# Attention with four float32 groups a unit, denominators set beside numerators, and the projection and output halves inside the runs of scores

**Trace summary.** One profiled execution on the slowest core, in us unless ns is written; L12 is line 12 of the kernel. 1 busy time (PEld: TensorE's weight loads), 2 busy tenths in 40 slices (PEclk: granted clock), 3 DMA queues, 4 the chain that ended last, 5 costly groups with the idle time before them and its releaser, 6 DMA issues. The chain is left out here.

```text
span 1998.4 us, 27812 instructions
## 1 busy us (share of the span) xinstructions
PE 1887.1 (94%) x9512; PEld 1382.3 (69%) x9513; DVE 982.0 (49%) x1605; ACT 735.2 (37%) x1432; POOL 665.2 (33%) x500
## 2 busy tenths in 40 slices
PE   4999999999999859799999999989999999999999
PEld 2444444445444347698988999968788888888887
DVE  3677777777777438432333323245523233333333
ACT  1566667666666622343333433331001010101010
POOL 3576776767775616311111111111101001010100
PEclk7899999999999969999999999989999999999999
DMA  6786767676765063433333232253503021211111
GB/s 123 113 134 102 116 100 131 102 116 99 134 91 76 22 217 108 152 117 117 117 117 117 73 119 77 79 184 90 170 31 95 22 84 31 73 42 63 42 43 42
DMA packets 117636, 193.89 MB, mean 97 GB/s; under 512 B 11856, under 2 KB 43600, under 8 KB 117552
## 3 DMA queue, kind: packets, MB, share of 16 engines
q1 hardware_dynamic: 106912, 157.93, 35.3%
q0 software_dynamic: 10640, 34.87, 6.0%
HBM read 99.40 MB, written 42.21 MB: 71 GB/s over the span
## 5 line engine op out<-in xcount | busy, mean ns | idle before, releaser
L382 DVE TENSOR_REDUCE maxcol<-ps_m 128x1 f32<-128x512 f32 x512 | 342.5, 684 | 180.4 <-PE ps_m L525 173.4
L321 ACT ACTIVATE e<-ps_e 128x512 f32<-128x512 f32 x512 | 297.4, 596 | 191.1 <-PE ps_e L520 190.3
L126 POOL TENSOR_TENSOR e<-e 128x2048 f32<-128x2048 f32 x64 | 225.1, 3517 | 99.1 <-ACT e L321 99.1
L1416 ACT ACTIVATE s_silu<-s_ps_g 128x512 f32<-128x512 f32 x77 | 46.0, 598 | 560.9 <-PE s_ps_g L1539 560.9
L1384 POOL DMA_INDIRECT s_chosen<-routed,s_slot_now x64 | 63.4, 991 | 565.8 <-DVE s_total L1470 555.2
L520 PE MATMUL ps_e<-qside,kside 98*128 98x512 f32 x512 | 241.8, 475 | 9.2 <-ACT e L321 7.4
L1495 DVE TENSOR_TENSOR s_h_f<-s_silu,s_ps_u 128x512 f32<-128x512 f32 x77 | 53.0, 688 | 394.2 <-PE s_ps_u L1539 365.8
L520 PEld LDWEIGHTS ps_e<-qside,kside 98*128 98x128 f32 x512 | 96.4, 189 | 213.1 <-ACT e L321 175.4
L525 PE MATMUL ps_m<-kside,qside 97*128 97x512 f32 x512 | 215.3, 424 | 17.7 <-DMA qside<-row_mask 14.2
L1054 DVE TENSOR_TENSOR e_h_lo<-e_ps_h,e_h_hi 128x256 fp32r<-128x256 f32 (+1 forms) x136 | 41.9, 350 | 222.3 <-ACT e_h_hi L869 222.3
L1551 PE MATMUL s_ps_y<-s_d_hi,s_h_hi 128*128 128x512 f32 x352 | 137.8, 392 | 2.5 <-DVE s_h_lo L1452 1.9
(11 more groups left out here) (241 smaller groups left out, 3919.3 us busy)
## 6 DMA issues: line engine op xcount, KB each, us to landing
routed<-keep_y SPq DMA_DIRECT2D x68, 256.0 KB, 2.0
kside<-q_hi SPq DMA_DIRECT2D x64, 256.0 KB
qside<-qm_hi SPq DMA_DIRECT2D x64, 256.0 KB
x_f<-in_x SPq DMA_DIRECT2D x16, 512.0 KB, 4.0
kside<-q_lo SPq DMA_DIRECT2D x32, 256.0 KB
qside<-qm_lo SPq DMA_DIRECT2D x32, 256.0 KB
attn<-xo SPq DMA_DIRECT2D x32, 256.0 KB, 3.9
keep_rows<-attn SPq DMA_DIRECT2D x8, 1024.0 KB, 5.6
```

The lines of the kernel that those rows point to most:

```text
L126: eng.tensor_tensor(into, into, e[k + 1][:, heads, :], ALU.add).then_inc(done, 1)
L321: act.activation(e[kb][:, g, :], ps_e[g % 2][:, :], ACT.Exp, scale=SCALE).then_inc(e_done, 1)
L382: dve.reduce_max(maxcol[par][:, g * KB + kb:g * KB + kb + 1], ps_m[g % 2][:, :], AX.X).then_inc(max_done, 1)
```

**Starting point.**

| what | us |
| --- | --- |
| median of 3 runs | 1990.24 (1988.9 to 1992.98) |
| profiled execution, its own time | 2000.18 |
| span in the profile | 1998.4 |
| TensorE matmuls busy in the span | 1887.1 (94%) |
| VectorE, ScalarE, GpSimd busy in the span | 982.0, 735.2, 665.2 |
| TensorE busy in 600 to 660 us, and in 660 to 720 us | 58.99 and 44.57 |

**Computes.**

```python
# x (16, 256, 512), mask (16, 512), Wq and Wo (256, 256), 8 heads of 32; dense float32
xt = jnp.transpose(x, (0, 2, 1))
q = xt @ Wq.T
qh = q.reshape(B, T, NH, dk).transpose(0, 2, 1, 3)
scores = scale * jnp.einsum('bhqd,bhkd->bhqk', qh, qh)      # keys are the queries
cmask = mask[:, None, None, :]
rmask = mask[:, None, :, None]
logits = (scores * cmask + (1.0 - cmask) * NEG) * rmask
attn = jax.nn.softmax(logits, axis=-1)
ctx = jnp.einsum('bhqk,bhkd->bhqd', attn, qh)                # values are the queries too
ctx = ctx.transpose(0, 2, 1, 3).reshape(B, T, D)
out = ctx @ Wo.T
hidden = jnp.transpose(out, (0, 2, 1))                       # (16, 256, 512)
# then a router over 8 experts (top 2), the experts, a shared expert, and
# x + moe_out + shared_out * shared_gate
```

**Modification.** It gathers the plain float32 matmuls of a unit in one group at the second turn (`g` = 1) of each key block. Denominators, which stood alone at `g` = 3 of blocks 1 and 3, stand in the groups of blocks 0 and 1 of the next unit, ahead of or behind the numerators. Projection goes to the last turn of block 0 and the output matmuls to the last turn of block 2, one half of a batch's rows a unit in place of both in an odd unit; the transposes of output rows follow the same way, half a batch a unit. Values are turned and copied one unit earlier, into a fifth buffer. The copies of ScalarE, the reciprocals and a half addition of VectorE and the subtraction `x_lo` of GpSimd move to fit. Attention can take one unit's step more at its end.

```diff
--- before
+++ after
@@ -23,6 +23,7 @@
...
+    INVERT = {(2, 1): (0, 1), (2, 3): (2,), (3, 1): (3,)}
     def sb(name, shape, dt):
...
@@ -56,7 +57,8 @@
...
-    v = [sb(f"v{n}", [P, KB, HG, DK], f32) for n in range(RING)]
+    VALUES = RING + 1
+    v = [sb(f"v{n}", [P, KB, HG, DK], f32) for n in range(VALUES)]
...
@@ -116,6 +118,14 @@
...
+    def batches(u):
+        odd = u % 2
+        return odd, (u - 4 - odd) // 2, (u - 4 + odd) // 2
+    def a_batch(b):
+        return 0 <= b < NB
     def add_pair(eng, u, pair, heads, done):
...
@@ -175,13 +185,12 @@
             if n % 2 == 1:
                 if known(i, n, 7):
...
-                if known(i, n, -3, hi=NU):
-                    for half in range(KT):
-                        b = 2 * i + (n - 3) // 2
-                        upto(sp, o_done, KT * b + half + 1)
-                        sp.dma_start(attn[bass.ds(b * D + half * P, P), :], xo[half][:, :]).then_inc(stored[half], 16)
-        run_units(step, -4, 4)
+            half, b = 1 - n % 2, (u - 4 + n % 2) // 2
+            if 0 <= b < NB:
+                upto(sp, o_done, KT * b + half + 1)
+                sp.dma_start(attn[bass.ds(b * D + half * P, P), :], xo[half][:, :]).then_inc(stored[half], 16)
+        run_units(step, -4, 5)
         for half in range(KT):
...
@@ -213,6 +222,11 @@
...
+            if n % 2 == 1 and known(i, n, 5):
+                w = 2 * i + (n + 5) // 2
+                bp = (n + 5) // 2 % 2
+                pool.wait_ge(xhi_done, w + 1)
+                pool.tensor_tensor(x_lo[:], x_f[bp][:], x_hi[:], ALU.subtract).then_inc(x_split, 1)
             if known(i, n):
...
             if known(i, n, 4):
@@ -227,11 +241,6 @@
...
-            if n % 2 == 1 and known(i, n, 5):
-                w = 2 * i + (n + 5) // 2
-                bp = (n + 5) // 2 % 2
-                pool.wait_ge(xhi_done, w + 1)
-                pool.tensor_tensor(x_lo[:], x_f[bp][:], x_hi[:], ALU.subtract).then_inc(x_split, 1)
...
@@ -266,11 +275,11 @@
...
         def copy_values(i, n):
-            w, slot = RING * i + n + 3, (n + 3) % RING
+            w = RING * i + n + 4
...
-            upto(act, num_mm, KB * (w - RING + 1))
-            act.activation(v[slot][:].rearrange("p k g d -> p k d g"),
+            upto(act, num_mm, KB * (w - VALUES + 1))
+            act.activation(v[w % VALUES][:].rearrange("p k g d -> p k d g"),
...
         def copy_q(i, n, high):
@@ -284,22 +293,19 @@
...
+        def copy_out_rows(b, half):
...
+        def copy_turned_rows(b, half):
...
+        def copy_partial(b):
...
@@ -321,7 +327,7 @@
...
         def step(i, n):
-            even, odd = n % 2 == 0, n % 2 == 1
+            odd, turned, projected = batches(RING * i + n)
             if isinstance(i, int) and RING * i + n == 0:
...
@@ -334,22 +340,22 @@
                 for g in range(HG):
                     if known(i, n):
...
+                    if (kb, g) == (0, 1) and known(i, n, 1):
+                        copy_maxima(i, n)
+                    if (kb, g) == (0, 1) and known(i, n, -2):
...
+                    if kb == 1 and g < 2 and known(i, n, 4):
+                        copy_q(i, n, g)
+                    if (kb, g) == (1, 2) and odd and known(i, n, 5):
+                        x_high(i, n)
+                    if (kb, g) == (1, 3) and a_batch(turned):
+                        copy_turned_rows(turned, odd)
+                    if (kb, g) == (2, 2) and odd and a_batch(turned):
+                        copy_partial(turned)
+                    if (kb, g) == (3, 0) and a_batch(projected):
+                        copy_out_rows(projected, 1 - odd)
+                    if (kb, g) == (3, 1) and known(i, n, 4):
                         copy_values(i, n)
...
@@ -380,15 +386,16 @@
                         if kb == 0 and g == 0:
...
-                    if g == 1 and kb == 1 and known(i, n, -1):
+                    if g == 1 and kb == 0 and known(i, n, -1):
...
-                    if g % 2 == 1 and kb >= 2 and known(i, n, -1):
-                        at, par = 2 * (kb - 2) + g // 2, (n - 1) % 2
-                        c = slice(at * T // PARTS, (at + 1) * T // PARTS)
+                    if (kb, g) in INVERT and known(i, n, -1):
+                        par = (n - 1) % 2
...
-                        dve.reciprocal(den[par][:, c], den[par][:, c]).then_inc(over_done, 1)
-                if kb == 3 and n % 2 == 0 and known(i, n, -4, hi=NU):
-                    b = 2 * i + (n - 4) // 2
+                        for at in INVERT[kb, g]:
+                            c = slice(at * T // PARTS, (at + 1) * T // PARTS)
+                            dve.reciprocal(den[par][:, c], den[par][:, c]).then_inc(over_done, 1)
+                odd, b, _ = batches(u)
+                if kb == 3 and odd and a_batch(b):
...
@@ -415,7 +422,7 @@
...
             for g in range(HG):
-                last = nc.tensor.matmul(ps_num[g * DK:(g + 1) * DK, :], v[n % RING][:, kb, g, :], e[kb][:, g, :],
+                last = nc.tensor.matmul(ps_num[g * DK:(g + 1) * DK, :], v[u % VALUES][:, kb, g, :], e[kb][:, g, :],
...
@@ -434,7 +441,7 @@
         def turn_values(i, n):
-            w, par = RING * i + n + 3, (n + 3) % 2
+            w, par = RING * i + n + 4, n % 2
...
             for k in range(KB):
...
@@ -450,56 +457,84 @@
         def turn_maxima(i, n):
...
+            u = RING * i + n
+            odd, turned, projected = batches(u)
+            upto(pe, max_done, (u + 2) * KB * HG)
+            if odd:
+                upto(pe, o_done, KT * (turned + 1))
...
+                upto(pe, o_done, KT * turned + 1)
+                upto(pe, lg_done, turned)
...
+        def turn_rows(u, b, half):
+            upto(pe, o_done, KT * b + half + 1)
+            upto(pe, lg_done, b)
+            if u + 1 < NU:
+                pe.wait_ge(mt_done, u + 2)
...
             for k in range(KB):
...
+        def partial_logits(b):
...
             for k in range(KB):
...
+        def logits(u, b):
+            pe.wait_ge(partial_done, b + 1)
+            if a_batch(b + 1):
+                pe.wait_ge(o_done, KT * (b + 1) + 1)
             for half in range(KT):
...
+        def out_rows(u, b, half):
...
+            if u + 1 < NU:
+                pe.wait_ge(mt_done, u + 2)
+            if half:
+                pe.wait_ge(xt_done, KT * b + 1)
+            else:
+                upto(pe, partial_done, b)
+            upto(pe, lg_done, b - 1 + half)
...
+            s = b % 2 * UPB
...
+        def fp32_group(i, n, kb, before):
+            u = RING * i + n
+            odd, turned, projected = batches(u)
+            if kb == 0 and known(i, n, -1):
+                denominators(u - 1, 0)
+            if before:
+                numerators(*before)
+            if kb == 0 and known(i, n, 1):
+                turn_maxima(i, n)
+            if kb == 1 and known(i, n, -1):
+                denominators(u - 1, 1)
+            if kb == 1 and a_batch(turned):
+                turn_rows(u, turned, odd)
+            if kb == 2 and odd and a_batch(turned):
+                partial_logits(turned)
+            if kb == 2 and known(i, n, 4):
+                turn_values(i, n)
+            if kb == 3 and odd and a_batch(turned):
+                logits(u, turned)
         def step(i, n):
...
+            odd, turned, projected = batches(u)
             if isinstance(i, int) and u == 0:
...
@@ -523,26 +558,12 @@
...
+                    if g == 3 and kb == 0 and known(i, n, 4):
...
+                    if g == 1:
+                        fp32_group(i, n, kb, before)
+                    if g == 3 and kb == 2 and a_batch(projected):
+                        out_rows(u, projected, 1 - odd)
...
```

More of the change, by code:

```diff
@@ L285, in copy_q @@
             act.activation((q_f, q_hi)[high][par][:], ps_q[:, :], ACT.Copy).then_inc(q_done, 1)
-        def copy_out_rows(i, n, half):
-            b = 2 * i + (n - 3) // 2
+        def copy_out_rows(b, half):
             act.wait_ge(o_mm, KT * b + half + 1)
@@ L292, in copy_out_rows @@
             act.activation(xo[half][:], ps_o[:, :], ACT.Copy).then_inc(o_done, 1)
-        def copy_turned_rows(i, n, half):
-            b = 2 * i + (n - 4) // 2
+        def copy_turned_rows(b, half):
             act.wait_ge(xt_mm, KT * b + half + 1)
@@ L299, in copy_turned_rows @@
             act.activation(xo_t[:, :, half * P:(half + 1) * P], ps_o[:, :].rearrange("p (k d) -> p k d", k=KB), ACT.Copy).then_inc(xt_done, 1)
-        def copy_partial(i, n):
-            b = 2 * i + (n - 4) // 2
+        def copy_partial(b):
             act.wait_ge(partial_mm, b + 1)
@@ L336, in step @@
                         weights(i, n, kb, g)
-                    if (kb, g) == (0, 2) and known(i, n, -2):
+                    if (kb, g) == (0, 1) and known(i, n, 1):
+                        copy_maxima(i, n)
+                    if (kb, g) == (0, 1) and known(i, n, -2):
                         context_high(i, n)
-                    if (kb, g) == (0, 3) and known(i, n, 1):
```

(45 more changed lines are left out.)

**Estimate beforehand.** TensorE was taken to bound attention; 38 us of transitions would go and waits from bunched work return, leaving 39.3 us a pair, near 19 us less over 16 pairs. Predicted 1970 us, range 1947 to 1991.

**Outcome.** New time over old: 0.9963, so close to no change.

| kernel | median us | runs | ratio to the kernel before (95%) |
| --- | --- | --- | --- |
| before | 1993.03 | 12 | |
| after | 1985.07 (1980.99 to 1989.31) | 12 | 0.9963 (0.9952 to 0.9973) |

The change takes 8.0 us off the median. The three early runs of the kernel before had a median of 1990.24. The profiled execution after took 1980.99 us, with a span of 1979.2, the fastest of its twelve, and the one before took 2000.18, so the spans differ by more than the kernels do. The code behind attention is the same, and yet it took 1273.6 us in the one and 1261.2 in the other. The start of the experts' first transposes therefore measures attention: 724.80 us before, 718.03 after, 6.8 us less.

The account below looks back on a forecast made before the run.

Parts of the forecast that it names:

- TensorE bounds attention and the arithmetic stays: Attention, about the first 650 us: TensorE is busy 117.29 of each 120 us, and its arithmetic is unchanged.
- Twelve transitions a pair go, at 0.2 us each, 2.4 us: Float32 groups among scores: 12 fewer a pair at about 0.2 us each, 38 us over 16 pairs.
- The waits that come back, 1.2 to 1.3 us a pair: Bunched scores wait for ScalarE and VectorE, in blocks 1 and 3, leaving a pair at 39.3 us.
- Block 1 of odd units: ScalarE's exponentials, numerator, q and x_hi copies and turned rows: up to 5.9 us against 4.2.
- Block 3: ScalarE's four exponentials, output copy and value copy take 4.1 us against TensorE's about 3.0.
- The wait for turned rows that I let go (0.55 us): At the layout, TensorE's wait for ScalarE, 0.55 us once a pair, was to go.
- The sum over 16 pairs: Attention: 1.1 to 1.2 us less a pair, near 19 us over 16 pairs.
- A tail longer by 2 us: End of attention: one short step more, about 2 us, taken as part of the range.

**Why the prediction had the direction and missed the size.**

The forecast was 1970 us, in a range of 1947 to 1991, with 0.79 for faster. The kernel came out at 1985.07, in the range and faster, with 8 us gained where 20 had been forecast. The change saved what it was made to save and paid most of it back, because the denominators, now beside the numerators, no longer stand between scores: with both groups put back there and everything else of the change kept, the kernel took 1965.8 us, 19 us less than the change.

In what follows a pair is two units, some 40 us of attention, which has 16 pairs. A transition is what matmuls take more because their neighbour is of another kind. The sums by pair are TensorE's intervals from start to start over the middle twelve pairs, in one profiled execution of each kernel.

**TensorE bounds attention and the arithmetic stays: right.** The work was 33.6 to 34.0 us a pair in every kernel, and it is TensorE's own intervals that account for the gain.

**Twelve transitions a pair go, at 0.2 us each, 2.4 us: somewhat too large, and one price for two kinds.** The trace shows 4.47 us of transitions before and 2.49 after, 2.0 us saved. A float32 group of four heads between two scores costs 0.31 us (0.33 instead of 0.23 us ahead of it, 1.00 instead of 0.88 itself, 0.34 instead of 0.23 for the next score), which is more than I took. A group of transposes costs 0.08, for it starts at the same 0.23 as a score and only slows the score behind it. I had priced all twelve from one numerator group, and without what the group itself takes more.

**The waits that come back, 1.2 to 1.3 us a pair: about right in sum, in part by luck.** They grew from 2.0 to 3.3 us. Block 1 of odd units, where ScalarE copies the numerators, q twice, the rounded input `x_hi` and the turned output rows between its exponentials, was named and was there (0.86 us plus restarts). Block 3, where ScalarE copies output rows and the values, was named at over 1 us a unit and has 0.67 in even units and 0.26 in odd ones. I had added up the lengths of ScalarE's instructions there, 4.1 us, but where none waits an exponential starts 0.49 us behind the one ahead of it and not 0.60, and the value copy takes 0.89 us of the engine and not 1.1; so counted the block holds 3.3 us, against TensorE's 3.0. The wait for turned rows that I let go (0.55 us) came back in another dress, as 0.47 us and a restart for the copy of the partial logits ahead of the output matmuls. Not seen at all was that GpSimd's subtraction `x_lo`, now ahead of its addition in odd units, makes the row of maxima, which comes by DMA, land late in some even units: with the subtraction put back behind, no wait for that row is left between 120 and 640 us, and the kernel took 1982.0 us, with an interval that overlaps that of the change. In the kernel after with exponentials and maxima of half the columns that wait held TensorE up to 2.7 us at a time.

**The sum over 16 pairs: the step that failed most.** The forecast took 1.1 to 1.2 us for each of 16 pairs, 19 us, and attention ended 6.8 us earlier. The middle twelve pairs earned 0.85 us each, 10.2 us where the forecast has some 14. The other four, counted at the full rate for some 5 us, gave 3.4 us back. At unit 3 the new kernel was 1.7 us behind (122.47 against 120.77 us), units 27 to 30 took 0.1 us longer, and the stretch behind them 1.6 us. So of the 12 us that are missing some 8 are at the ends and near 4 in the middle. A tail longer by 2 us was foreseen, but as a part of the range, and not in the sum. Together 10.2 - 1.7 - 0.1 - 1.6 = 6.8 us, as attention's end shows.

**The start, in one unit.** At unit 2 the new kernel was still 1.2 us ahead (101.14 against 102.35 us). Then TensorE waited 1.76 us for the row of maxima, up to 117.89, and its granted clock was 0.50, half of the full 1.00, from 118.5 to 121.9, where the group of denominators took 1.71 us in place of 0.88; I estimate 1.6 us of slower matmuls in that stretch, from its intervals against the same ones elsewhere. In the run with the subtraction `x_lo` put back there is neither this wait nor the lower clock, and unit 3 came at 121.40.

**The cause, as the runs show it.** The gain of a middle pair is the small difference of two large terms, 2.0 us of transitions saved and 1.3 us of waits returned (the 0.2 us that are left to 0.85 fall in what the sums count as work), and the returned part comes mostly from one piece of the change. Where a denominator group stood between scores it was TensorE's own work during which ScalarE and VectorE caught up. With both groups put back between scores the kernel took 1965.8 us, 27 us under the kernel before and 19 under the change, with 1.2 us more of transitions and 2.1 us less of waits a pair. With only the group of block 1 back it took 1973.2 us, with only that of block 3, 1987.1. That ScalarE is the one that was late in block 1 is shown by the run in which its `x_hi` copy was cut to 32 of 512 columns: the wait there went (0.86 to 0.10 us) and the kernel took 1978.2 us. The ends follow the same piece: with both groups back unit 3 came at 118.19 us in place of 122.47, and the stretch behind unit 30 took 61.6 us in place of 64.5.

**What was not the cause.** In the kernel after, the exponentials of block 0 wait 58.4 us in all for the denominators that they would overwrite. With the first pair's denominators in block 3's group, so that nothing holds them, the kernel took 1991.5 us, worse than the change: the wait at the end of even units fell from 0.67 to 0.27 us, and another of 0.45 us opened in their block 1.

**What stays open.** The single pieces don't add up: by medians the two denominator groups are worth -2 us (within the intervals) and 12 us alone, and 19 together, since a wait taken away at one place is partly met at the next. In what way the denominators' place acts on the stretch behind the last full units, where TensorE waits for one copy after another, was not tested by itself.

**What to carry to other kernels.**

Before merging small groups of work on the bounding engine, look at what the others do in that time. A group that costs 0.3 us of transitions where ScalarE has five copies and four exponentials can be worth more than it costs; merge those where the other engines have slack, and keep one between the scores where they don't. Price each kind of neighbour from its own rows, price an engine's load by the distance of its starts and not by the lengths of its instructions, and count the steady rate only for the units that are steady. If the forecast is the difference of two terms of similar size, forecast the waits by place, as carefully as the saving.

**What the runs showed of the hardware.**

Where an addition of VectorE and one of GpSimd overlap, one of the two takes longer. VectorE's half addition took a mean of 1.22 us before, when GpSimd stood still, and takes 2.01 in the new order, where GpSimd adds its half at the same time. Two cases, first in VectorE's rows and then in GpSimd's:

```profile
437.51 2.83 DVE L136 TENSOR_TENSOR e<-e 128x1024 f32<-128x1024 f32 x1
458.22 1.29 DVE L136 TENSOR_TENSOR e<-e 128x1024 f32<-128x1024 f32 x1
```

```profile
436.89 2.38 POOL L136 TENSOR_TENSOR e<-e 128x1024 f32<-128x1024 f32 x1
458.39 3.38 POOL L136 TENSOR_TENSOR e<-e 128x1024 f32<-128x1024 f32 x1
```

GpSimd started first at 436.89 and took its 2.38 us, and VectorE ended about 1.1 us behind it. At 458.22 VectorE started first and kept 1.29 us, and GpSimd took 3.38 and ended 2.3 us behind it. The Trainium skill, "SBUF — State Buffer", section "SBUF: two separate sides", says of the pair of ports that the two share that whichever instruction starts first "gets the pair for the whole instruction" if VectorE's reads two SBUF inputs and GpSimd's reads SBUF, as both do here. The trace agrees: the second of the two ended behind the first by nearly its length alone (1.1 of 1.22 us, and 2.3 of 2.38).

The DMA of the row of maxima, 16 by 128 values, landed a median of 9.6 us after its issue in the kernel after (1.8 to 10.9), and 9.1 us before (120 to 640 us). It stands behind eight other DMAs in the same queue, six of them of 256 KB. The last two rows of attention have none of these ahead of them, and landed after 1.8 us each, in both kernels. In a unit of 19 to 20 us the 9.6 us are half the time, and a delay of the queue's earlier entries by one GpSimd subtraction (2.39 us) did reach the next unit's first score: with it put behind the work on q those waits were gone.

Between 70 and 680 us the granted clock fell to 0.50 once in the kernel after (118.5 to 121.9 us) and, within its middle pairs, six times for 3.4 us in the one with halved exponentials and maxima, each time right behind a wait of TensorE of 1.2 to 2.7 us for that row, and a group of denominators in such a stretch took 1.71 us in place of 0.88. So a wait cost more than its length.

After a wait TensorE also loses about 0.1 us more: the score at 316.37 us in the kernel after waited 0.37 us, and the next matmul came 0.31 us behind it in place of 0.23.
